# The order of several waits in 23 functions, and one more filler matmul in the front

**Profiler page.** The page is one execution under the profiler, slowest core; times in us unless marked ns, Lnnn a source line. Parts: engine busy times, 40 slices in busy tenths (PEclk is TensorE's granted clock), DMA queues, the critical chain, the costliest instruction groups (busy, mean ns, idle before and its releaser), DMA issues.

```text
span 68.1 us, 1596 instructions
## 1 busy us (share of the span) xinstructions
PE 60.8 (89%) x456; PEld 52.3 (77%) x456; DVE 48.0 (70%) x336; ACT 36.2 (53%) x122; POOL 20.2 (30%) x68
## 2 busy tenths in 40 slices
PE   3998899959969689899899997999999999999950
PEld 2697768947947547668599775799999999999940
DVE  2008768899999999999999977346524556484560
ACT  0705864657599943101727472369773566588500
POOL 6200241200810597836666897020000000000000
DMA  0869999997100000000000000000000000001001
GB/s 0 287 175 306 368 438 419 414 433 308 58 0 0 0 0 0 5 5 0 0 14 0 0 0 0 0 0 0 5 0 0 10 0 0 0 0 39 0 0 39
DMA packets 1882, 5.65 MB, mean 83 GB/s; under 512 B 209, under 2 KB 1106, under 8 KB 1490
## 3 DMA queue, kind: packets, MB, share of 16 engines
q1 hardware_dynamic: 1586, 5.16, 20.2%
q10 hardware_dynamic: 288, 0.40, 1.6%
HBM read 5.43 MB, written 0.13 MB: 82 GB/s over the span
## 4 chain that ended last, share of the span: by engine, by line
PE 54%; DVE 34%; issue 3%; ACT 3%; POOL 2%; DVEq 0%; ACTq 0%; POOLq 0%
PE wide L738 11%; PE wide L757 9%; DVE rest L1326 9%; DVE best L1321 6%; DVE best L1332 5%; PE wide L464 5%; PE wide L656 4%; PE wide L667 4%; PE wide L686 3%; DVE left L1353 2%; DVE left L1342 2%; PE wide L503 2%; PE chain L656 2%; DVE acc L1511 2%; DVE pair_top L1348 1%
## 5 line engine op out<-in xcount | busy, mean ns | idle before, releaser
L464 PE MATMUL wide<-busy 128*128 128x256 bf16 x95 | 13.8, 289 | 1.2 <-DVE busy L1214 1.2
L464 PEld LDWEIGHTS wide<-busy 128*128 128x128 bf16 x95 | 9.8, 105 | 3.2 <-DVE busy L1214 1.2
L1109 ACT ACTIVATE hid<-wide,later 128x128 f32<-128x128 f32 x32 | 9.1, 364 | 3.4 <-PE wide L738 3.4
L738 PE MATMUL wide<-xt,w 128*128 128x128 f32 x64 | 8.6, 279 | 0.0
L757 PE MATMUL wide<-w,hid 128*128 128x128 f32 x56 | 8.0, 278 | 0.0
L738 PEld LDWEIGHTS wide<-xt,w 128*128 128x128 f32 x64 | 7.9, 192 | 0.0
L757 PEld LDWEIGHTS wide<-w,hid 128*128 128x128 f32 x56 | 7.1, 192 | 0.2
L1326 DVE MATCH_REPLACE8 rest<-best,scores 128x64 f32<-128x64 f32 x32 | 6.5, 208 | 0.0
L295 POOL TENSOR_TENSOR pairs<-best 128x32 f32<-128x32 f32 (+3 forms) x20 | 4.6, 263 | 6.1 <-DVE best L1332 6.1
L1332 DVE MAX8 best<-rest 128x8 f32<-128x64 f32 x32 | 5.9, 211 | 0.0
L1321 DVE MAX8 best<-scores 128x8 f32<-128x64 f32 x32 | 5.6, 212 | 0.0
(11 more groups left out here) (195 smaller groups left out, 136.8 us busy)
## 6 DMA issues: line engine op xcount, KB each, us to landing
w<-w_dram SPq DMA_DIRECT2D x2, 1024.0 KB, 11.6
mlpw<-mlpw_dram SPq DMA_DIRECT2D x1, 1280.0 KB, 9.6
keyw<-keyw_dram SPq DMA_DIRECT2D x2, 512.0 KB, 6.9
const<-const_dram ACTq DMA_DIRECT2D x1, 264.5 KB, 3.0
later<-later_dram SPq DMA_DIRECT2D x1, 176.0 KB, 7.3
patches<-patches_dram ACTq DMA_DIRECT2D x1, 128.0 KB, 2.8
tok_w<-tok_w_dram SPq DMA_DIRECT2D x1, 128.0 KB, 2.6
patches<-patches_dram SPq DMA_DIRECT2D x1, 128.0 KB, 3.3
```

What stands on the lines that cost most here:

```text
L464: nc.tensor.matmul(bank[:, 0:256], busy[:, 0:128], busy[:, :], start=True, stop=True)
L738: last = nc.tensor.matmul(hid_bank[n % len(hid_bank)][:, f * 128:(f + 1) * 128], w1[:, e, f, :], xt[:, t, 1, :], start=True, stop=True)
L1109: last = nc.scalar.activation(hid[:, t, e, f, :], hid_bank[n % len(hid_bank)][:, f * 128:(f + 1) * 128], ACT.Relu, bias=b1[:, unit:unit + 1])
```

**Timings so far.**

| what | before |
|---|---|
| median of 3 runs | 69.91 us (69.87 to 70.12) |
| the profiled execution's own time | 69.89 us |
| its span in the trace | 68.1 us |
| TensorE busy | 60.8 us (89%), 456 instructions |
| VectorE busy | 48.0 us (70%), 336 instructions |
| ScalarE busy | 36.2 us (53%), 122 instructions |
| GpSimd busy | 20.2 us (30%), 68 instructions |
| shares of the chain that ended last | PE 54%, DVE 34%, issue 3%, ACT 3%, POOL 2% |

**Computes.**

```python
h = _L0_tok_ref(x, W, b, gamma, beta)             # patches @ W + b, layernorm
h = h + _L0_attn_ref(_layernorm(h), proxy)        # 16 proxies, causal over the 4 patches of a clip
h = h + _L0_ffn_ref(_layernorm(h), W_q, keys, down_embed, up_embed)
#   8 heads: top 16 of 64 scores on either side, top 16 of their sums, softmax times gelu
h = h + _L1_attn_ref(_layernorm(h), We1, be1, We2, be2, Wk1, bk1, Wk2, bk2)
#   two-layer maps to keys, queries and values, softmax attention within a clip
h = h + _L1_ffn_ref(_layernorm(h), gate_w, gate_b, w1, b1, w2, b2)
#   8 experts, the two best by gate, softmax over the two
```

**Modification.** In 23 functions the `wait_ge` lines change places. The semaphores and values stay the same. The wait for the constants, which stood alone ahead of ScalarE's list, moves into the first `log_var`. The waits for the zeroed tiles stand behind the others. The first run of fillers on TensorE has 12 matmuls instead of 11. The core of the diff:

```diff
             def divide(t, n):
+                pool.wait_ge(inv16_ready, len(WEIGHED) * t + n + 1)
                 pool.wait_ge(expo_ready, GROUPS * t + (hs.stop - 1) // GHEADS + 1)
-                pool.wait_ge(inv16_ready, len(WEIGHED) * t + n + 1)
...
             def turn_h0(t):
+                pe.wait_ge(rstd_diag_ready, t + 1)
                 pe.wait_ge(scaled_ready, t + 1)
-                pe.wait_ge(rstd_diag_ready, t + 1)
...
             def proxy_attention(t):
+                pe.wait_ge(mix_t_ready, t + 1)
                 pe.wait_ge(prods_t_ready, t + 1)
-                pe.wait_ge(mix_t_ready, t + 1)
...
             def clip_logits(t):
+                pe.wait_ge(query_ready, t + 1)
                 pe.wait_ge(key_ready, t + 1)
-                pe.wait_ge(query_ready, t + 1)
...
             def expert_output(t, e):
+                if t == 0 and e == 1:
+                    pe.wait_ge(h_ready[0], 4)
+                pe.wait_ge(hid_ready, EXPERTS * t + e + 1)
                 if t == 0 and e == 0:
                     pe.wait_ge(w2_s, 16)
-                if t == 0 and e == 1:
-                    pe.wait_ge(h_ready[0], 4)
...
-                pe.wait_ge(hid_ready, EXPERTS * t + e + 1)
...
             pe.wait_ge(busy_set, 1)
-            stay_warm(11)
+            stay_warm(12)
             token_bias(0)
...
             def log_var(t, n):
                 act.wait_ge(var_ready[t], nth(t, n) + 1)
+                if t == 0 and n == 0:
+                    act.wait_ge(consts_set, 3)
...
             def spread_rstd(t):
+                act.wait_ge(rstd_ready[t], 1)
                 if t == 0:
                     act.wait_ge(const_s, 16)
-                act.wait_ge(rstd_ready[t], 1)
...
             def top_exps(t, n):
+                act.wait_ge(top_shift_ready, len(WEIGHED) * t + n + 1)
                 act.wait_ge(kappa_ready, t + 1)
-                act.wait_ge(top_shift_ready, len(WEIGHED) * t + n + 1)
...
-            act.wait_ge(consts_set, 3)
             log_var(0, 0)
...
             def keep_mix_t(t):
+                dve.wait_ge(mix_t_done, t + 1)
                 dve.wait_ge(zeros_set, 2)
-                dve.wait_ge(mix_t_done, t + 1)
...
             def add_expert(t, e):
-                dve.wait_ge(expert_done, EXPERTS * t + e + 1)
                 before = acc[:, t, e, :]
                 if e == 0:
                     dve.wait_ge(gate_w_ready, t + 1)
...
                 else:
                     dve.wait_ge(acc_ready[t], e)
+                dve.wait_ge(expert_done, EXPERTS * t + e + 1)
```

More of the change, by code:

```diff
@@ L340, in pair_weights @@
                 hs = slice(*WEIGHED[0])
+                pool.wait_ge(weight_ready[0], t + 1)
                 pool.wait_ge(taken_ready, t + 1)
-                pool.wait_ge(weight_ready[0], t + 1)
                 pool.tensor_tensor(share[:, t, hs, :], taken[:, t, :, :], weight[:, t, hs, :],
@@ L389, in centre_h1 @@
             def centre_h1():
+                pool.wait_ge(var_ready[0], 3)
                 pool.wait_ge(h_ready[0], 2)
-                pool.wait_ge(var_ready[0], 3)
                 pool.tensor_tensor(h1_centred[:, :], h[:, 0, 1, :], mv[:, 0, 2, 0:1].to_broadcast([128, D]),
@@ L396, in add_value_bias @@
             def add_value_bias(t):
+                pool.wait_ge(h_ready[t], 3)
                 if t == 0:
                     pool.wait_ge(later_s, 16)
-                pool.wait_ge(h_ready[t], 3)
                 pool.tensor_tensor(h_bias[:, t, :], h[:, t, 2, :], later[:, LC["be2"]],
@@ L404, in centre_h0 @@
             def centre_h0(t):
+                pool.wait_ge(var_ready[t], 2)
                 pool.wait_ge(h_ready[t], 1)
-                pool.wait_ge(var_ready[t], 2)
                 pool.tensor_tensor(h0_centred[:, t, :], h[:, t, 0, :],
@@ L412, in spread_total @@
             def spread_total(t):
+                pool.wait_ge(mix_sum, t + 1)
                 if t == 0:
                     pool.wait_ge(const_s, 16)
-                pool.wait_ge(mix_sum, t + 1)
                 pool.tensor_tensor(total_diag[:, t, :], ident, total[:, t, 0:1].to_broadcast([128, 128]),
@@ L538, in residual_t @@
             def residual_t(t):
+                pe.wait_ge(total_diag_ready, t + 1)
                 pe.wait_ge(h0_centred_ready, t + 1)
-                pe.wait_ge(total_diag_ready, t + 1)
                 if t == 1:
@@ L624, in residual_up @@
             def residual_up():
+                pe.wait_ge(scores_ready, len(SCORED) * TILES)
                 pe.wait_ge(h_ready[0], 2)
-                pe.wait_ge(scores_ready, len(SCORED) * TILES)
                 nc.tensor.matmul(up_bank[:, 0:128], ident, h[:, 0, 1, :], start=True, stop=False)
@@ L957, in token_scale @@
             def token_scale(t):
+                act.wait_ge(rstd_ready[t], 3)
                 act.wait_ge(mix_inv, t + 1)
-                act.wait_ge(rstd_ready[t], 3)
                 nc.scalar.activation(kappa[:, t:t + 1], rstd[:, t, 2:3], ACT.Copy, scale=inv[:, t, 0:1])\
@@ L1004, in pair_exp @@
             def pair_exp(t, g):
+                act.wait_ge(shifted_ready, GROUPS * t + g + 1)
                 act.wait_ge(kappa_ready, t + 1)
-                act.wait_ge(shifted_ready, GROUPS * t + g + 1)
                 hs = slice(g * GHEADS, (g + 1) * GHEADS)
@@ L1244, in token_centre @@
             def token_centre(t):
+                dve.wait_ge(var_ready[t], 1)
                 if t == 0:
                     dve.wait_ge(const_s, 16)
-                dve.wait_ge(var_ready[t], 1)
                 nc.vector.scalar_tensor_tensor(scaled[:, t, :], chain[t][:, 0:D], mv[:, t, 0, 0:1],
@@ L1253, in token_out @@
             def token_out(t):
+                dve.wait_ge(rstd_ready[t], 1)
                 dve.wait_ge(scaled_ready, t + 1)
-                dve.wait_ge(rstd_ready[t], 1)
                 nc.vector.scalar_tensor_tensor(h[:, t, 0, :], scaled[:, t, :], rstd[:, t, 0:1],
@@ L1278, in keep_prods_t @@
             def keep_prods_t(t):
+                dve.wait_ge(prods_t_done, t + 1)
                 dve.wait_ge(zeros_set, 1)
-                dve.wait_ge(prods_t_done, t + 1)
                 nc.vector.tensor_copy(prods_t[0:PROXIES, t, :], prods_bank[t][0:PROXIES, 384:512])\
@@ L1379, in expert_mix @@
             def expert_mix(t):
+                dve.wait_ge(expert_w_done, t + 1)
                 dve.wait_ge(zeros_set, 3)
-                dve.wait_ge(expert_w_done, t + 1)
                 if t == 0:
@@ L1474, in gate_keep @@
             def gate_keep(t):
+                dve.wait_ge(gate_exp_ready, t + 1)
                 dve.wait_ge(gate_left_ready, t + 1)
-                dve.wait_ge(gate_exp_ready, t + 1)
                 nc.vector.scalar_tensor_tensor(gate_raw[:, t, :], gate_left[:, t, 0:EXPERTS], TAKEN,
@@ L1515, in add_biases @@
             def add_biases(t):
+                dve.wait_ge(acc_ready[t], BIASES_AT[t])
                 dve.wait_ge(b2_done, t + 1)
-                dve.wait_ge(acc_ready[t], BIASES_AT[t])
                 nc.vector.tensor_tensor(acc[:, t, 0, :], chain[t][:, 384:512],
```

**Predicted.** VectorE's selection chain, then TensorE's matmuls were taken as the limit, with only hand-overs around them open to gain: -0.03 front, -0.20 middle, +0.01 tail, sum -0.22 us, likeliest 69.68 us, within 69.35 to 69.98.

**Outcome.** Run time went down by 0.78%.

| | before | changed |
|---|---|---|
| median | 69.91 us (69.37 to 70.36) | 69.47 us (68.86 to 70.57) |
| ratio to before | | 0.9922, 95% interval 0.9893 to 0.995 |

So the change takes off 0.55 us (1 - 0.9922 of 69.91; 0.35 to 0.75), where 0.22 was forecast. Run a second time beside before, the same kernel gave 0.991 (0.988 to 0.9941).

The account below looks back on a forecast made before the run.

Parts of the forecast that it names:

- The price of one late wait: Moving a late wait to the front was worth about 0.10 us on TensorE, and an estimated 0.05 us on ScalarE and GpSimd.
- TensorE's long stretch: TensorE's stream of matmuls from about 42 us to the end, which the change was said not to shorten.
- the two long stretches: VectorE's selection chain, about 13 to 33 us, and TensorE's matmuls from about 42 us; the change was said to shorten neither.
- the filler's price: Twelfth filler at the start: 0.23 us against the gain, counted as 0.17 since part may hide behind the bias transfer.
- the middle: Hand-overs between the two long stretches: clip_logits 0.10, top_exps and divide 0.05 each, about -0.20 us at most.
- Front: Hand-overs before the selection: log_var and spread_rstd 0.05 us each, turn_h0 0.10, together 0.20; net about -0.03 after the filler.
- The tail: add_expert's swap at the end: the last addition starts no sooner, 0 to +0.02 us.

**Why the prediction was right in direction and too small in size.**

**The cause.** Where an instruction has two waits, the one written first goes with the instruction and the others become steps of their own ahead of it in the engine's queue. If the wait that ends last is one of the others, the instruction starts later by that step and by the issue behind it. The new order of the waits made the whole measurable gain: with the orders alone the kernel took 0.9927 of before (0.9897 to 0.9957), with the filler alone 0.9993 (0.9955 to 1.0031), with both 0.9922 (0.9893 to 0.995). The Trainium skill, Perfetto Trace Analysis, section Identifying Dependency Chains, says that an instruction with several waits may get separate semaphore instructions ahead of it for the further conditions; this case's traces agree, and show which one stays: in the kernel before, the last addition has a queue step that waits for the sum before it, which was written second, and in the changed kernel one that waits for the matmul, which is then written second. A late wait among these steps costs 0.06 to 0.09 us, as the next paragraph shows.

**The price of one late wait was right.** The forecast took 0.10 us on TensorE from the trace and put 0.05 us on ScalarE and GpSimd as an estimate. Measured from the semaphore's event to the start of the instruction, a late wait that moved to the front took TensorE from 0.135 to 0.044 us (the first clip logits), ScalarE from 0.083 to 0.024 (the spread of rstd), GpSimd from 0.133 to 0.068 (the sum of h and the value bias) and VectorE, which the forecast did not price, from 0.093 to 0.023 (the experts' mix of tile 1), with hardly 0.002 us of difference between traces. In the rows: the start of the matmul that turns the scaled tokens went from 0.14 to 0.04 us behind its input, that of the first clip logits from 0.14 to 0.05 us, and from the first statistics to the start of the spread of rstd on ScalarE, across two such waits, it took 1.12 us (6.15 - 5.03) instead of 1.23 (6.44 - 5.21).

**Step that failed: TensorE's long stretch is not shortened.** The forecast held that the change acts only before, between and behind the two long stretches, and so gave the waits inside TensorE's stretch no price; it named no row for that, though the chain of waits does show matmul after matmul there and no issue time. Yet from the first matmul on the halves to the last addition it took 23.31 us instead of 23.49. With the new order in only four functions (the experts' mix, the clip logits, the experts' outputs and their additions) it took 23.31 as well, and with the new order everywhere but in these four 23.50. The gain sits in four pieces of the chain. They read before, with a row of eight passes for comparison:

```profile
43.64 0.46 PE chain L636 x2
...
45.66 0.60 PE wide L757 x4
...
51.57 0.45 PE chain L701 x2
...
55.89 0.89 PE wide L757 x8
...
56.89 1.04 PE wide L757 x8
```

With the new orders the four take 0.39, 0.54, 0.39 and 0.98 us, together 0.25 less; 0.03 go back in the gate's matmuls behind the first piece, which take 0.15 instead of 0.12, and 0.04 at the end, which leaves 0.18 us. The first of them is a hand-over of VectorE, whose product of the experts' mix starts 0.11 us after the matmul that it reads ends (43.27 - 43.16) and 0.04 us after it with the new order (42.61 - 42.57); the other three are TensorE's own waits. Such a wait inside a run of matmuls is written in the chain as a longer matmul, 1.04 us for eight passes where eight others take 0.89, and not as "issue".

**Step that failed: the filler's price.** It was counted at 0.17 us against the gain. Alone it moved the first statistics from 5.21 to 5.23 us; the time, 0.9993 of before, moved by less than its interval (0.31 us down to 0.22 us up), so the 0.02 us rest on the trace. It ran in time that was idle already: the loads of the weights for the bias matmul, which wait for the transfer of the bias, start at 3.5 us with 11 fillers and with 12, with 11 after 0.29 us of idle time, and the tokens' matmuls behind them start at 4.13 us, against 4.09 to 4.14 us with 11 fillers where that transfer was not late. The forecast had seen this as a part that may hide; it was nearly all. The profile calls that idle time "issue", but it is the wait for that transfer: in four traces with 11 fillers its last semaphore event came at 3.40 to 3.94 us, and the load started 0.10 to 0.11 us behind it in each. In the three with 12 fillers the event came by 3.38 us and the load at 3.49 to 3.50.

**Term that was mis-sized: the middle.** It was put at 0.20 us, 0.10 of it from the first clip logits. From the product that writes xt to the first matmul on the halves it took 8.80 to 8.82 us instead of 8.87, in every trace with the orders of GpSimd and ScalarE, and 8.87 in the trace that has the clip logits' order but not theirs. So the clip logits gave nothing there, and the others 0.05 to 0.07. Another 0.05 to 0.06 us came from VectorE's selection (20.20 to 20.22 us instead of 20.26 to 20.27), where nothing had been counted: VectorE stood idle there for 0.09 to 0.10 us, waiting for a quotient of GpSimd (its product share, at 28.62 us before), and for 0.03 to 0.04 us in the five traces with GpSimd's orders.

**Front: right where it runs free.** The gross 0.20 us was forecast for log_var, the spread of rstd and the matmul behind it. From the first statistics to that matmul it took 1.78 us before, with the filler alone and with the new order in the four functions alone, and 1.57, 1.56 and 1.57 us in three traces with the new orders. In a fourth it took 1.92 us: there the clock rose only at 7.13 us, and TensorE was still busy with tile 1's token matmuls and three fillers. In a fifth it took 2.20 us: that is the one in which tile 1's patches came late. Hence from the first statistics to the first maximum of VectorE's selection it took 7.64 to 7.90 us with the front's orders where no transfer was late by much, against 7.95 to 7.96 without them.

**The tail was read rightly, and costs a little more.** The forecast said that the last addition would gain nothing from its swap and lose up to 0.02 us; it lost 0.04. The last matmul's end at 64.91 us (64.30 + 0.61) and the last addition's start at 65.02 us lie 0.11 us apart, against 0.07 before (65.72 to 65.79). Before, the queue step was the wait for the sum before it, which ended at 65.69 us; now it is the wait for the matmul:

```profile
64.30 0.61 PE L757 MATMUL chain<-w,hid 128*128 128x128 f32 x4
65.02 0.35 DVE L1512 SCALAR_TENSOR_TENSOR acc<-chain,gate_w,acc 128x128 f32<-128x128 f32 x1
```

**The sum.** The forecast's -0.22 us was made of -0.03 in the front, -0.20 in the middle and +0.01 at the end (from 69.91 us this gives 69.69; it wrote 69.68). Measured are 0.06 + 0.07 + 0.18 = 0.31 us behind the first maximum, and 0.05 to 0.31 in the front: 0.36 to 0.62 us, which covers the measured 0.55. The forecast's range, 69.35 to 69.98 us, holds the measured 69.47, in part by luck: the gain of the long stretch was missing, the filler was charged too much, and the middle was put too high, which made up for a part of it. The outcome that came, faster by over 0.5%, had been given 0.36, less than the 0.57 of no change within 0.5%. How much of the front's gain an average execution keeps, the traces do not show, as each is one execution.

**What to carry to other kernels.**

Write the wait that ends last first, on the engine that sets the end above all, and decide for each instruction which one that is from the trace. It need not pay everywhere: for the last addition here the matmul and the sum before it end within 0.03 us of one another, and putting the matmul's wait second cost 0.04 us. Look for the cost also inside an engine that seems gapless, by comparing rows with the same number of passes. Where a change touches the front, cut the span into stages before judging, so that a late transfer, or a clock that rises early or late in one execution, is not taken for an effect.

**What was not expected of the hardware.**

TensorE's clock rose at different points in executions that had done the same. The fillers ran back to back from 1.17 us on. In three executions with 12 fillers the four token matmuls of tile 0 that follow them took 1.06, 0.86 and 0.65 us in the timeline; with 11 or 13 fillers it was 1.06 us in four executions and 0.94 in one. Two fillers take 0.22 us later in the run, twelve at the start 2.74 us; that is the upper level of 2.4 GHz against the lower of 1.2. The column of the granted clock reads 1.00 in all of these stretches all the same, since the record of the granted clock, where a trace has one, begins only with the rise. These records begin, at 1.00, at 4.22 and 4.66 us in the two executions of the changed kernel (0.65 and 0.86 us), and at 5.32, 6.12 and 7.13 us in three with 11 fillers.

The Trainium skill, TensorE: Matmul & The Clock Gate, Part 1, says that the gate's beat does not start anew with the kernel, so that the point of the rise varies, by 500 ns either way. These traces agree that it varies, but over 2.9 us, from 4.22 to 7.13 us, with the fillers from 1.17 us on in all of them. They do not show that a twelfth filler brings an earlier rise: with 12 fillers alone, in the kernel before, it had not come when the token matmuls of tile 0 ended at 5.19 us. Nor do so few executions exclude that it makes an early rise more frequent.
